# Transposes of the first layer's norm in steps 11 and 15 of an image instead of 6 and 10

### What does this kernel compute?

```python
def _L0_conv_ref(x, ln_scale, ln_bias, w_qkv, b_qkv, w_out, b_out):
    x_norm = (x - mu) * jax.lax.rsqrt(var + EPS) * ln_scale + ln_bias
    x_flat = x_norm.reshape(b, n, c)
    qkv = x_flat @ w_qkv + b_qkv
    ...
    attn = jnp.einsum('bqhd,bkhd->bhqk', q, k) * scale      # 8 heads of 16, 1024 x 1024 each
    attn = jax.nn.softmax(attn, axis=-1)
    out = jnp.einsum('bhqk,bkhd->bqhd', attn, v).reshape(b, n, c)
    out = out @ w_out + b_out
    return x + out.reshape(b, h, w, c)

def _forward(feature_map, ...):
    tokens = feature_map.reshape(B, S, C) @ Win + b_in
    t = _layernorm(tokens, g1, be1)
    q, k, v = heads(t @ Wq), heads(t @ Wk), heads(t @ Wv)
    pk, pv = pool2d(k), pool2d(v)                           # 64 pooled positions
    ...                                                     # the 16 with the largest scores are kept
    tokens = residual + attn_out
    t2 = _layernorm(tokens, g2, be2)
    ff = jax.nn.gelu(t2 @ Wf1 + bf1, approximate=False) @ Wf2 + bf2
    tokens = (residual + ff) @ Wout + bout
```

### What was edited?

The transposes of the first layer's norm for the next image, and with them the drains on ScalarE, stand in steps 11 and 15 instead of 6 and 10. It holds for images 2 to 7, which are prepared during images 1 to 6; image 1 keeps steps 8 and 10, and image 0 is prepared ahead of the steps. The functions that use the constant are otherwise the same.

```diff
 AT_LN0, AT_LN0_FIRST = 11, 22
-AT_XN, AT_XN_SECOND = (6, 10), (8, 10)
+AT_XN, AT_XN_SECOND = (11, 15), (8, 10)
 AT_Q, AT_K, AT_V, AT_TOKX = (17, 19), (21, 23), (25, 29), (32, 37)
```

### What does the profiler show before the change?

The page is one execution under the profiler, slowest core; times in us unless marked ns, Lnnn a source line. Parts: engine busy times, 40 slices in busy tenths (PEclk is TensorE's granted clock), DMA queues, the critical chain, the costliest instruction groups (busy, mean ns, idle before and its releaser), DMA issues.

```text
span 809.6 us, 14186 instructions
## 1 busy us (share of the span) xinstructions
PE 762.6 (94%) x5001; PEld 364.6 (45%) x5001; DVE 503.5 (62%) x1512; ACT 605.2 (75%) x686; POOL 162.2 (20%) x198
## 2 busy tenths in 40 slices
PE   7889988999999999999999999999999998999967
PEld 5522333345443545345543555345453544334655
DVE  5512545678657775678657775677736783466764
ACT  3597779787887788787987788878887867876313
POOL 2530503410331221410321212410310201100000
PEclk8999999999999999999999999999999999999979
DMA  2543243532433342522523333422414332400100
GB/s 64 105 81 82 51 67 72 105 51 43 94 69 75 55 69 51 121 51 44 101 54 82 64 57 63 111 49 48 77 36 103 66 53 41 109 9 2 32 1 27
DMA packets 44732, 51.32 MB, mean 63 GB/s; under 512 B 15728, under 2 KB 33776, under 8 KB 44656
## 3 DMA queue, kind: packets, MB, share of 16 engines
q1 hardware_dynamic: 44656, 50.35, 32.2%
HBM read 5.45 MB, written 4.19 MB: 12 GB/s over the span
## 4 chain that ended last, share of the span: by engine, by line
PE 61%; ACT 15%; issue 6%; DVE 5%; ACTq 0%; DVEq 0%
PE O L651 21%; PE S L636 15%; ACT Pr L904 10%; PE BC L665 6%; PE BC L657 3%; PE BC L706 2%; PE BC L765 2%; PE BC L684 2%; PE A L665 2%; PE BC L780 2%; PE A L589 2%; ACT hT L953 1%; ACT L904 1%; ACT L953 1%; ACT E L938 1%
## 5 line engine op out<-in xcount | busy, mean ns | idle before, releaser
L904 ACT ACTIVATE Pr<-S 128x1024 f32<-128x1024 f32 x512 | 491.5, 1029 | 116.0 <-PE S L636 112.3
L651 PE MATMUL O<-Pr,Va 128*32 128x512 f32 x2048 | 255.0, 602 | 1.6 <-DVE OT L1130 0.9
L636 PE MATMUL S<-Qs,Ks 49*128 49x512 f32 x1024 | 216.0, 468 | 23.9 <-ACT Pr L904 21.8
L636 PEld LDWEIGHTS S<-Qs,Ks 49*128 49x128 f32 x1024 | 87.1, 184 | 170.8 <-ACT Pr L904 135.5
L651 PEld LDWEIGHTS O<-Pr,Va 128*32 128x32 f32 x2048 | 49.6, 109 | 103.5 <-issue 95.8
L1130 DVE STREAM_TRANSPOSE OT<-O 128x512 f32<-128x512 f32 x32 | 22.8, 714 | 55.4 <-PE O L651 55.2
L1235 DVE TENSOR_REDUCE r<-BC 128x1 f32<-128x512 f32 x56 | 35.9, 683 | 17.3 <-PE BC L706 17.3
L478 POOL TENSOR_SCALAR xn<-X,ln 128x128 f32<-128x128 f32 x56 | 45.8, 829 | 3.3 <-DVE ln L1043 3.3
L517 POOL TENSOR_TENSOR q1l<-q1T,q1h 128x1024 fp32r<-128x1024 f32 x7 | 16.7, 2381 | 142.1 <-DVE q1h L1187 142.1
L509 POOL TENSOR_TENSOR squares<-qh 128x1024 bf16<-128x1024 f32 x7 | 13.3, 1893 | 153.0 <-DVE hot L1257 112.8
L531 POOL TENSOR_TENSOR tokx<-tokx_new,tok_bias 128x1024 f32<-128x1024 f32 x8 | 18.9, 2366 | 120.0 <-DVE tokx_new L1049 120.0
(11 more groups left out here) (232 smaller groups left out, 986.9 us busy)
## 6 DMA issues: line engine op xcount, KB each, us to landing
Qs<-qh SPq DMA_DIRECT2D x128, 64.0 KB, 2.3
Ks<-kh SPq DMA_DIRECT2D x128, 64.0 KB, 2.3
Q1s<-q1h SPq DMA_DIRECT2D x56, 128.0 KB, 2.4
X<-in_x_dram SPq DMA_DIRECT2D x8, 512.0 KB, 4.1
Qs<-ql SPq DMA_DIRECT2D x64, 64.0 KB, 2.3
Ks<-kl SPq DMA_DIRECT2D x64, 64.0 KB, 2.3
attnT<-On SPq DMA_DIRECT2D x128, 32.0 KB, 2.0
out_dram<-Y SPq DMA_DIRECT2D x16, 256.0 KB, 2.8
```

Source lines behind the costliest of these rows:

```text
L636: mm = pe.matmul(S[:, c, a * HALF:(a + 1) * HALF], Ks[head, j, kb * P:(kb + 1) * P], Qs[head, j, c * HALF:(c + 1) * HALF], start=True, sto ...
L651: mm = pe.matmul(O[r:r + 32, :], Va[:, kb, 2 * j + a, :], Pr[:, (STEPS * n + s) % 3, c, a * HALF:(a + 1) * HALF], start=(kb == 0), stop=(k ...
L904: act.activation(Pr[:, g % 3, c, :], S[:, c, :], ACT.Exp, scale=SCALE).then_inc(probs_ready, 1)
```

### How fast was the old version?

| | |
|---|---|
| time, median of 3 runs | 808.82 us (807.91 to 809.05) |
| the profiled execution | 811.36 us, span 809.6 us |
| TensorE matmul busy | 762.6 us (94%) |
| ScalarE busy | 605.2 us (75%) |
| VectorE busy | 503.5 us (62%) |
| GpSimd busy | 162.2 us (20%) |
| chain that ended last, by engine | PE 61%, ACT 15%, issue 6%, DVE 5% |
| mean granted clock of TensorE | 0.985 |

### What was expected?

The prediction took TensorE and ScalarE in turn to set the time around the change. A gain of 6 x 0.3 = 1.8 us over six images stood behind its forecast of 807.0 us, range 804.9 to 808.9.

### Did it help?

Faster: a run takes 0.5% less time than it did.

The changed kernel takes 805.6 us (median of 8 runs, 803.66 to 807.61) against 809.26 us for the kernel before (8 runs, 807.65 to 810.85): a ratio of 0.995, 95% interval 0.9929 to 0.997. It is faster by 0.5%, about 4 us. The forecast was 807.0 us, 1.8 us less. The direction and the range hold, the size is half of what was measured.

What follows compares the result with a forecast made beforehand.

Steps and rivals of the forecast that it cites:

- emptying step 6 saves 0.59 us: Step 6, TensorE's chain: four transposes, 0.59 us, leave from ahead of scores and feed-forward matmuls; chain starts 0.6 us earlier.
- A lead of 1.0 us when step 12's scores end: Steps 10 to 12: without transposes and drains in step 10, TensorE's run ends near 410.4 instead of 411.4.
- the task in step 15 takes the lead from 1.0 down to 0.2 to 0.4 us: Steps 15 and 16: added transposes, 0.6 us, and ScalarE's drains, 1.16 us, leave a lead of 0.2 to 0.4 us.
- Six images, 1.8 us in all: Whole kernel: the change acts in six images at 0.3 us each, 1.8 us gained, with total work unchanged.
- The way to a slower kernel, 812.2 us: Steps 10 and 11 give nothing, last drain's 1.16 us all on chain: 3.4 us more; slower given chance 0.10.
- VectorE and the loads did not notice the change: VectorE and loads, whole kernel: claimed that they shouldn't notice the change; no size given.

### Why was the prediction right in direction and half the size?

**The main cause.** The gain comes from moving the second half's task, four transposes and the two drains of their bank, out of step 10. There it cost 0.94 us in image 2, by the lead: how much earlier than in the kernel before an exponential starts, counted from the first one of its image. Of this, 0.57 us were the transposes on TensorE, which stood alone between the multiply and the scores, and 0.37 us ScalarE's drains, which could begin only after the multiply of two steps and the transposes behind it, when ScalarE had idled for 0.72 us. In step 11 or 15, beside another task and without a multiply in the step, the same work costs about 0.4 us. With one half alone moved from step 10 to step 11 the kernel took 805.78 us against 808.91 us and led by 0.57 us in image 2; the full change leads by 0.55. Moving the other half from 6 to 11 gives nothing: left out it gives 0.38 us at step 8, and in step 11 it takes 0.37 back (0.94 without the task at step 12, 0.57 with it).

The prices of one half, all from leads in image 2:

```
step 6    0.38 us   transposes alone, drains free
step 10   0.94 us   0.57 transposes + 0.37 drains
step 11   0.37 us
step 15   0.41 us
step 12   1.14 us   behind the multiply, and other drains queue behind its own
change:   0.37 + 0.41 - 0.38 - 0.94 = -0.54 us per image
```

A multiply ahead is not the whole of it: step 6 has one too and cost only its transposes. With the drains of the kernel before cut to 8 of 512 columns the lead at step 8 was 0.00 us. In the kernel before the chain goes on there from TensorE through VectorE to the Gelu, and not through the exponentials that stand behind the drains:

```profile
392.75 1.93 PE BC L765 x4
...
394.71 0.76 DVE hT L1302
...
396.83 0.71 ACT hT L953
```

In image 1, where every step before 13 has its own multiply, the task was dearer: left out it gives 1.1 us by step 10 and 2.46 by step 13, and in step 11 one half takes 1.14 us back. There the drains cost, too: with them cut to 8 of 512 columns in the changed kernel, image 1 was 0.57 us shorter.

**That emptying step 6 saves 0.59 us: too much.** The transposes did stand in TensorE's chain, but once they were gone the scores of step 7 waited for the exponentials of step 6, which stood behind two drains of the second norm. Left out, the transposes give 0.38 us in an image without other waits, 0.3 in others. A piece of the chain can be taken away only until the next engine is the limit, and here ScalarE's exponentials took over after 0.38 us of the 0.59.

**A lead of 1.0 us when step 12's scores end: the number came out,** 0.96 us in image 2, but by luck, as two errors cancel. Step 6 gave less, and the transposes in step 11 cost less: the scores of steps 11 and 12 start 3.03 us apart (220.76 and 223.79) where they were 2.64 us apart (223.64 and 226.28), so four transposes beside the output matmuls cost 0.39 us and not 0.60. Alone in step 10 the same four cost 0.58: from the multiply's start to the scores 2.44 us (221.20 to 223.64) with them and 1.86 (218.90 to 220.76) without. The Trainium skill, "TensorEngine Tiling (Array Packing)", Tiling Modes, says that changing the tiling mode drains TensorE. The trace agrees in direction: the multiply uses 128x32 tiles, the scores 49 rows and the transposes the full array, so the transposes alone between two of them add such a change and beside full-array matmuls they add none, a difference of 0.19 us; no run here separates it from other start-up costs.

**That the task in step 15 takes the lead from 1.0 down to 0.2 to 0.4 us: the term that was mis-sized.** It took 0.41, and about 0.55 us per image stayed, where the sum used 0.3. The forecast charged TensorE 0.6 us for the transposes and then let ScalarE's 1.16 us of drains set the next exponential and everything behind it. The first was 0.4. The second was true for one exponential, late by 0.20 us in step 16, and no further: with the drains cut to 8 of 512 columns the lead at step 18 of image 2 was the same 0.55 us. With the thin drains ScalarE idled 0.50 us before the exponentials of step 16 and 0.58 before those of step 17; the full drain used up the first, and 0.23 of the second, which was 0.35 us with it. The transposes come first in step 15, so ScalarE finds bank `A` full when its exponentials end, and drains at once. The Trainium skill, "TensorE: Matmul & The Clock Gate", Architectural detail, calls ScalarE a strict FIFO; the traces agree, as a drain that waits for its bank holds back the exponentials behind it (0.73 us of idle time when the second half stood in step 12), and the one in step 15, whose bank was full, held them back by its own work alone, 0.20 us in one step.

**Six images, 1.8 us in all: low.** With image 2's price the estimate is 6 x 0.54 = 3.2 us. The profiled pair shows 3.8 us from image 1 to 7 (0.57, 0.57, 0.73, 0.39, 1.04 and 0.49 us). Between steps 6 and 18 the changed kernel's lead grows by 0.43 to 0.55 us in each of images 2 to 6. What is above that in images 3 and 5 comes from step 3, where TensorE waited 0.3 and 0.6 us in the kernel before ahead of the first layer's output projection, and not in the changed one. The transfers of `attnT` are what that task waits for. In the kernel before, image 5:

```profile
473.12 0.49 PE S L636 x2
473.62 0.57 issue
474.19 2.02 PE BC L665 x16
```

Such waits, 0.1 to 0.6 us, stood in other images in other kernels, also some with the same tasks. In images 2 to 6 they sum to 0.5 to 1.2 us in the five profiles with a half in step 6 and to 0, 0 and 0.3 us in the three without. Whether that is the change or chance stays open: one profile of each kernel cannot say, and it was not tried. In images 1 and 4 some of the gain was lost again, 0.3 and 0.2 us, from step 18 to step 19, where the second layer's scores wait for transfers into `Q1s`; with the task left out altogether this took up to 1.08 us of an image.

**The way to a slower kernel, 812.2 us,** needed steps 10 and 11 to give nothing and all 1.16 us of the last drain on the chain. Neither happened: step 10 gave 0.94 us, and in image 2 that drain cost nothing at step 18. VectorE and the loads did not notice the change, as forecast, apart from the two transfer waits above.

### What carries over to other kernels?

A task that one engine fills and another drains is cheap where its input is ready before the draining engine ends its regular work, and dear where it stands behind a long piece of the filling engine and the draining engine's next work is on the chain: the same transposes and drains cost 0.37 or 0.41 us in steps 11 and 15, without a multiply, and 0.94 or 1.14 us in steps 10 and 12, behind one. In step 6, also behind one, they cost 0.38 us, as the chain did not pass through the next exponentials. Before such a task is moved, look at the drain's row in the timeline: idle time ahead of it that ends on the task's own matmul (here 0.72 us) shows that it will delay whatever queues behind. And price both the place left and the place taken; of two halves moved here one gave the whole gain and the other nothing, by the prices of image 2.

### What did the runs show of the hardware?

Four 128x128 transposes in fp32 cost TensorE 0.58 us alone between narrow-tiled matmuls and 0.39 us beside full-array ones, at the full clock, both in image 2. The instructions ahead of image 1, the same in all kernels here, took up to 2.8 us more or less from one profile to the next, with stretches at the lower granted clock at different places in the first 40 us, so spans of single profiles are compared here only from the same step on.
